# Attention values in two 64-column array tiles, with row sums added up on GpSimd and a new order of maxima

**Profiler page.** The page is one execution under the profiler, slowest core; times in us unless marked ns, Lnnn a source line. Parts: engine busy times, 40 slices in busy tenths (PEclk is TensorE's granted clock), DMA queues, the critical chain, the costliest instruction groups (busy, mean ns, idle before and its releaser), DMA issues.

```text
span 242.1 us, 3727 instructions; the slowest of 8 cores (238.8 to 242.1 us)
## 1 busy us (share of the span) xinstructions
PE 215.7 (89%) x1246; PEld 179.3 (74%) x1246; DVE 178.4 (74%) x429; ACT 113.7 (47%) x261; POOL 103.3 (43%) x86
## 2 busy tenths in 40 slices
PE   0487699897999999999999999999999899989993
PEld 0344599787868985898589858985897599668972
DVE  2899999676986946995699569956896679665244
ACT  2275324364726365536653655456445463616310
POOL 4045080147742874177327723682368128702000
PEclk9999955899799999999999999999999999999999
DMA  6999500458122056206720682047107200400001
GB/s 167 269 336 315 123 3 4 137 170 225 59 65 65 9 134 224 65 3 129 238 65 1 119 249 65 0 120 245 65 3 199 99 1 8 142 0 0 3 0 43
DMA packets 12275, 25.21 MB, mean 104 GB/s; under 512 B 1472, under 2 KB 6880, under 8 KB 12256
## 3 DMA queue, kind: packets, MB, share of 16 engines
q1 hardware_dynamic: 12112, 24.91, 36.1%
q10 hardware_dynamic: 144, 0.07, 0.1%
HBM read 24.67 MB, written 0.29 MB: 103 GB/s over the span
## 4 chain that ended last, share of the span: by engine, by line
PE 46%; DVE 29%; issue 11%; ACT 9%; DMA 3%; DVEq 0%; SPq 0%
PE ps_v L380 10%; DVE qf L776 7%; PE ps_s L366 5%; PE ps_m L338 5%; PE ps_y L444 4%; DVE ksin L738 3%; DVE kcos L739 3%; PE ps_gu L432 3%; PE ps_v L281 3%; PE ps_gu L434 3%; PE ps_gu L433 3%; PE ps_y L419 3%; DVE routing L718 2%; PE ps_m L292 2%; DVE qsin L770 2%
## 5 line engine op out<-in xcount | busy, mean ns | idle before, releaser
L968 POOL TENSOR_TENSOR wlo<-raw,whi 128x512 fp32r<-128x512 f32 x24 | 30.9, 1289 | 44.8 <-ACT whi L604 44.0
L366 PE MATMUL ps_s<-qf,kf 128*128 128x256 f32 (+7 forms) x256 | 43.2, 307 | 0.0
L961 POOL TENSOR_TENSOR kf<-kcos,ksin 64x512 f32<-64x512 f32 x30 | 39.6, 1321 | 3.3
L792 DVE CUSTOM_DVE_ANT_0 ps_m<-ps_m,dmask 128x512 f32<-128x512 f32 x48 | 32.5, 711 | 9.8 <-PE ps_m L338 9.3
L366 PEld LDWEIGHTS ps_s<-qf,kf 128*128 128x128 f32 x256 | 36.8, 193 | 0.7
L957 POOL TENSOR_TENSOR ksin<-ksin,sink 128x512 f32<-128x512 f32 x15 | 19.6, 1306 | 37.7 <-DVE ksin L738 37.3
L380 PE MATMUL ps_v<-prob,vst 128*128 128x128 f32 (+7 forms) x120 | 35.1, 407 | 0.0
L432 PE MATMUL ps_gu<-xhi,whi 128*128 128x256 f32 x96 | 29.2, 304 | 2.2 <-DVE hf L829 2.2
L338 PE MATMUL ps_m<-khi,qhi 128*128 128x512 f32 x48 | 25.1, 558 | 5.5 <-ACT bfold L566 4.5
L433 PE MATMUL ps_gu<-xlo,whi 128*128 128x256 f32 x96 | 28.0, 292 | 0.0
L434 PE MATMUL ps_gu<-xhi,wlo 128*128 128x256 f32 x96 | 28.0, 292 | 0.0
(11 more groups left out here) (138 smaller groups left out, 419.7 us busy)
## 6 DMA issues: line engine op xcount, KB each, us to landing
raw<-in_e SPq DMA_DIRECT2D x24, 384.0 KB, 4.1
raw_a<-in_a SPq DMA_DIRECT2D x8, 512.0 KB, 7.1
raw_b<-in_b SPq DMA_DIRECT2D x8, 480.0 KB, 6.7
routing<-wT_scratch SPq DMA_DIRECT2D x4, 192.0 KB, 3.5
routing<-wT_scratch SPq DMA_DIRECT2D x12, 64.0 KB, 3.9
routing<-wT_scratch SPq DMA_DIRECT2D x8, 96.0 KB, 4.1
routing<-in_xk SPq DMA_DIRECT2D x2, 256.0 KB, 3.7
routing<-in_xk SPq DMA_DIRECT2D x1, 512.0 KB, 7.2
```

The source lines that it names most:

```text
L366: nc.tensor.matmul(ps_s[U % 2][:, at:at + w], kf[b][:, e, keys_of], qf[b][:, e, own], start=at == 0, stop=False, skip_group_check=True)
L792: nc.vector.tensor_tensor_reduce(out=s_ps[:, :], in0=s_ps[:, :], in1=bias, scale=-1.0, scalar=-MASKED, op0=ALU.add, op1=ALU.min, accum_out ...
L961: nc.gpsimd.tensor_tensor(kf[n % 2][HALF[e], e, cols], kcos[HALF[e], cols], ksin[HALF[e], cols], ALU.add).then_inc(k_sum, 1)
L968: nc.gpsimd.tensor_tensor(wlo[s][:, :], raw[s][:, 0:DOWN_AT], whi[s][:, :].bitcast(F32), ALU.subtract).then_inc(expert_lo, 1)
```

**Starting point.**

| | before |
|---|---|
| median of 3 runs | 243.72 us (243.68 to 245.44) |
| profiled execution, its own time | 243.87 us |
| its span, slowest core (core 5) | 242.1 us |
| spans of the 8 cores | 238.8 to 242.1 us |
| mean granted TensorE clock, core 5 | 0.964 |
| TensorE matmuls busy | 215.7 us (89%) |
| TensorE weight loads busy | 179.3 us (74%) |
| VectorE busy | 178.4 us (74%) |
| ScalarE busy | 113.7 us (47%) |
| GpSimd busy | 103.3 us (43%) |
| chain that ended last | PE 46%, DVE 29%, issue 11%, ACT 9%, DMA 3% |

**Task.**

```python
q_c = (q_latent @ wq_nope).reshape(b, t, H, DN)
q_r = (q_latent @ wq_rope).reshape(b, t, H, DR)
v = (kv_latent @ wv_up).reshape(b, t, H, D)
k_c = (kv_latent @ wk_nope).reshape(b, t, H, DN)
k_r = (kv_latent @ wk_rope).reshape(b, t, H, DR)
q_r = apply_rope(q_r, cos, sin)
k_r = apply_rope(k_r, cos, sin)
q = jnp.concatenate([q_c, q_r], axis=-1)
k = jnp.concatenate([k_c, k_r], axis=-1)
scores = jnp.einsum('bthd,bshd->bhts', q, k) * scale
scores = jnp.where(causal[None, None], scores, jnp.finfo(scores.dtype).min)
probs = jax.nn.softmax(scores, axis=-1)
out = jnp.einsum('bhts,bshd->bthd', probs, v).reshape(b, t, H * D)
...
h = jax.nn.silu(g) * u
h = h * masked_w[:, :, None]
out = jnp.einsum('tei,ehi->th', h, w_down_proj)
...
x = x + _L0_attn_ref(xn, ...) + _L0_ffn_ref(xn, ...)
```

**Patch.**

- `values`: the stationary side is now the 64 value columns alone. Each head has matmuls of its own, head 0 into partitions 0 to 63 of the bank and head 1 into 64 to 127. They were interleaved with the maxima and one expert tile; they now stand together, behind maxima 0 and 1 and `fold_b`.
- Row sums: GpSimd adds the `prob` tiles of the eight key tiles into `psum` (`add_probabilities`), unit by unit, and `add_sums` multiplies `psum` with ones, behind the values and into the bank's second half.
- GpSimd's order: the additions stand between the two halves of the key rotation and between the subtractions of the expert weights.
- `scale_values` works on 128 partitions with 256 columns instead of 64 with 512, one multiplication replaces two, and VectorE does it after maxima 0 and 1 instead of after all six.
- `SIDE` has another order (and `side` finds the bank's previous user accordingly); `fold_a` and `take_fold_a` come ahead of the turning of the maxima.

```diff
--- before.py
+++ after.py
@@ -64,7 +64,7 @@
 HALF = [slice(0, 64), slice(64, P)]
 MASK_ROWS = slice(STEP, 2 * STEP)
 
-SIDE = ["FA", "KR0", "KR1", "QR", "QL", "FB"] + [f"MX{u}" for u in range(NMAX)] + ["MT"]
+SIDE = ["KR0", "KR1", "QR", "QL", "MX0", "MX1", "FB", "MX2", "MX3", "MX4", "MX5", "FA", "MT"]
 
 BEFORE = list(range(3))
 GROUP_SLOTS = 4
...
-        qlat_hi, qlat_lo, vst = sb("qlat_hi", [P, 2, QN], F32R), sb("qlat_lo", [P, QN], F32R), sb("vst", [P, KT, P])
+        qlat_hi, qlat_lo, vst = sb("qlat_hi", [P, 2, QN], F32R), sb("qlat_lo", [P, QN], F32R), sb("vst", [P, KT, KVR])
+        ones, psum = sb("ones", [P, KVR]), sb("psum", [P, 2, QN])
...
-        lsum, lrec = wl_flat[0:64, 0:2 * QN], wl_flat[0:64, 2 * QN:2 * QN + 2 * QN // 32]
+        lsum, lrec = wl_flat[:, 0:QN], wl_flat[:, QN:QN + QN // 32]
         lwide = lsum
         on, bfold = sb("on", [P, QN]), sb("bfold", [P, C])
...
@@ -370,36 +373,40 @@
                 pe.wait_ge(mrow_done, KT * p + sum(len(unit) for unit in UNITS[:u + 1]))
                 nc.tensor.matmul(ps_s[U % 2][:, 0:at], aux[:, :], auxm[:, UOFF[u]:UOFF[u] + at], start=False, stop=True, skip_group_check=True).then_inc(st_ready, 1)
 
-            def add_values(p, kt, ps, low, high, start, stop):
+            def add_values(p, kt, ps, low, high, start):
 
                 U = NU * p + next(u for u, unit in enumerate(UNITS) if kt in unit)
-                both = lambda ap: ap.rearrange("p (e q) -> p e q", e=2)
-                of_tile = lambda buffer: both(buffer[:, KOFF[kt]:KOFF[kt] + WIDE[kt]])[:, :, low - STEP * kt:high - STEP * kt]
-                to = both(ps[:, :])[:, :, low:high]
                 pe.wait_ge(exp_done, U + 1)
-                return nc.tensor.matmul(to, vst[:, kt, :], of_tile(prob), start=start, stop=stop, skip_group_check=True)
-
-            def values(p, i):
-                kt = PACK_ORDER[i]
-                if i == 0:
-                    ge(pe, on_done, 2 * p)
-                    if p == 0:
-                        pe.wait_ge(taken, 3)
-                        pe.wait_ge(filled, 2)
-                mm = add_values(p, kt, ps_v, STEP * kt, QN, i == 0, i == KT - 1)
-                if i == KT - 1:
-                    mm.then_inc(val_done, 1)
+                for e in range(2):
+                    at = KOFF[kt] + e * WIDE[kt] // 2 - STEP * kt
+                    nc.tensor.matmul(ps[HALF[e], low:high], vst[:, kt, :], prob[:, at + low:at + high], start=start, stop=True, skip_group_check=True)
+
+            def add_sums(p, ps, low, high):
+
+                pe.wait_ge(added, KT * (p + 1))
+                for e in range(2):
+                    mm = nc.tensor.matmul(ps[HALF[e], QN + low:QN + high], ones[:, :], psum[:, e, low:high], start=False, stop=True, skip_group_check=True)
+                mm.then_inc(val_done, 1)
+
+            def values(p):
+                ge(pe, on_done, p)
+                if p == 0:
+                    pe.wait_ge(taken, 3)
+                    pe.wait_ge(filled, 2)
+                for kt in PACK_ORDER:
+                    add_values(p, kt, ps_v, STEP * kt, QN, kt == PACK_ORDER[0])
+                add_sums(p, ps_v, 0, QN)
 
             def last_values(t):
 
                 p, seen = PAIRS - 1, [kt for kt in PACK_ORDER if STEP * kt < (t + 1) * P]
                 if t == 0:
-                    pe.wait_ge(on_done, 2 * p)
+                    pe.wait_ge(on_done, p)
                 else:
                     pe.wait_ge(gated, IT)
                 for kt in seen:
-                    mm = add_values(p, kt, LAST_V[t], max(STEP * kt, t * P), (t + 1) * P, kt == seen[0], kt == seen[-1])
-                mm.then_inc(val_done, 1)
+                    add_values(p, kt, LAST_V[t], max(STEP * kt, t * P), (t + 1) * P, kt == seen[0])
+                add_sums(p, LAST_V[t], t * P, (t + 1) * P)
...
@@ -503,24 +510,23 @@
                     gate_up(b)
                 scores(p, 4)
                 down(a)
-                fold_b(p)
                 if more:
                     for u in range(2):
                         maxima(n, u)
-
-                    gate_after = 1 if b is not None and p > 0 else KT - 1
-                    for i in range(KT):
-                        values(p, i)
-                        if i < 4:
-                            maxima(n, 2 + i)
-                        if i == gate_after:
-                            gate_up(c)
+                    fold_b(p)
+                    values(p)
+                    for u in range(2, 4):
+                        maxima(n, u)
+                    gate_up(c)
+                    for u in range(4, NMAX):
+                        maxima(n, u)
                     if b is not None:
                         down(b)
-                    turn_maxima(n)
                     if n + 1 < PAIRS:
                         fold_a(n + 1)
+                    turn_maxima(n)
                 else:
+                    fold_b(p)
                     last_values(0)
                     last_values(1)
...
-            nc.scalar.activation(vst[:, :, HALF[0]], ps_v[:, :].rearrange("p (t m) -> p t m", t=KT), ACT.Copy).then_inc(taken, 1)
+            nc.scalar.activation(vst[:, :, :], ps_v[:, :].rearrange("p (t m) -> p t m", t=KT), ACT.Copy).then_inc(taken, 1)
...
@@ -683,10 +689,10 @@
                 if c is not None:
                     half_tanh(c)
                     weights_hi(c + 2)
-                if more:
-                    take_maxima(n)
                 if n + 1 < PAIRS:
                     take_fold_a(n + 1)
+                if more:
+                    take_maxima(n)
 
         @block.vector
         def _(dve):
...
@@ -798,19 +804,16 @@
 
             def scale_values(p, step, ps, first, end):
 
-                both = lambda buffer: buffer.rearrange("p (e q) -> p e q", e=2)[:, :, first:end]
-                blocks = lrec.rearrange("p (e b) -> p e b", e=2)[:, :, first // 32:end // 32]
+                blocks = lrec[:, first // 32:end // 32]
                 dve.wait_ge(val_done, step + 1)
-                nc.vector.transpose(both(lsum), both(ps[HALF[1], :])).then_inc(l_step, 1)
+                nc.vector.transpose(lsum[:, first:end], ps[:, QN + first:QN + end]).then_inc(l_step, 1)
                 dve.wait_ge(l_step, 3 * step + 1)
-                nc.vector.reciprocal(blocks, lsum.rearrange("p (e b n) -> p e b n", e=2, n=32)[:, :, first // 32:end // 32, 0]).then_inc(l_step, 1)
+                nc.vector.reciprocal(blocks, lsum.rearrange("p (b n) -> p b n", n=32)[:, first // 32:end // 32, 0]).then_inc(l_step, 1)
                 dve.wait_ge(l_step, 3 * step + 2)
-                nc.vector.transpose(both(lwide), blocks.rearrange("p e (b o) -> p e b o", o=1).broadcast_to([64, 2, (end - first) // 32, 32])).then_inc(l_step, 1)
+                nc.vector.transpose(lwide[:, first:end], blocks.rearrange("p (b o) -> p b o", o=1).broadcast_to([P, (end - first) // 32, 32])).then_inc(l_step, 1)
                 dve.wait_ge(l_step, 3 * step + 3)
                 ge(dve, out_done, p)
-                for e in range(2):
-                    cols = slice(e * QN + first, e * QN + end)
-                    nc.vector.tensor_tensor(on[HALF[e], first:end], ps[HALF[0], cols], lwide[:, cols], ALU.mult).then_inc(on_done, 1)
+                nc.vector.tensor_tensor(on[:, first:end], ps[:, first:end], lwide[:, first:end], ALU.mult).then_inc(on_done, 1)
 
             def add_tokens(t):
                 dve.wait_ge(k_sum, 4 * PAIRS)
@@ -928,11 +931,12 @@
                 if b is not None:
                     hidden(b)
                 if more:
-                    for u in range(NMAX):
+                    for u in range(2):
+                        maximum(n, u)
+                    scale_values(p, p, ps_v, 0, QN)
+                    for u in range(2, NMAX):
                         maximum(n, u)
                     join_maxima(n)
-                if more:
-                    scale_values(p, p, ps_v, 0, QN)
                     hidden(c)
                     if n + 1 < PAIRS:
                         fold_low(n + 1)
@@ -961,6 +965,22 @@
                         nc.gpsimd.tensor_tensor(kf[n % 2][HALF[e], e, cols], kcos[HALF[e], cols], ksin[HALF[e], cols], ALU.add).then_inc(k_sum, 1)
                         pool.wait_ge(k_sum, 4 * n + 2 * c + e + 1)
 
+            def add_probabilities(p, u):
+
+                for kt in UNITS[u]:
+                    if kt == 0:
+                        continue
+                    of_tile = prob[:, KOFF[kt]:KOFF[kt] + WIDE[kt]].rearrange("p (e q) -> p e q", e=2)
+                    first = prob[:, 0:WIDE[0]].rearrange("p (e q) -> p e q", e=2)
+                    pool.wait_ge(exp_done, NU * p + u + 1)
+                    if kt == 1:
+                        ge(pool, val_done, p)
+                        nc.gpsimd.tensor_copy(psum[:, :, 0:STEP], first[:, :, 0:STEP]).then_inc(added, 1)
+                    else:
```

(38 more changed lines are left out.)

**Predicted.** No single engine bounds a round, but a loop through all of them. The turning 2.3 us later, partly absorbed, counted as 1.5 us in each of seven rounds, 10 us in all: 253.5 us, range 243 to 261.

**Outcome.** Run time went up by 9.4%.

| | before | after |
|---|---|---|
| median | 244.57 us (4 runs, 243.68 to 245.44) | 268.27 us (4 runs, 266.51 to 269.05) |
| ratio after / before | | 1.0936 (95% interval 1.0881 to 1.0991) |
| spans of the 8 cores | 238.8 to 242.1 us | 262.6 to 266.4 us |
| mean granted clock of a core | 0.964 to 0.993 | 0.910 to 0.935 |

The kernel became 9.4% slower, 23.7 us. The page of the profile after, slowest core (core 1): busy times, then the chain that ended last, then three of the costliest groups.

A forecast was written before the change was run, and what follows sets the result against it.

The forecast's parts named there:

- Direction and mechanism: Each round: GpSimd's additions make the sums ready near 144.9 us, TensorE waits over 2.5 us; slower by over 1%, chance 0.77.
- nine instructions for the additions: GpSimd, each round: 1,856 columns with the copy, put at 5.3 us.
- The saving on TensorE: Value matmuls, some 4.4 us a round before: 2.8 us expected for values and sums, saving 1.6 us a round.
- GpSimd keeping up: Rival: GpSimd's slack elsewhere takes the additions; 1.6 us in eight rounds come off, ending near 231 us; faster by over 1%, 0.15.
- the turning 2.3 us later: Behind sums, scaling, four maxima and joining, the turning of the maxima starts near 150.4 us instead of 148.06.
- 1.5 us a round on balance: Loss in each of seven rounds after lighter work behind the turning and some missing subtractions; 10 us in all.
- The sum of durations: Behind 144.9 us: sum matmuls 0.5, scaling 1.8, four maxima 2.8, joining 0.4, up to the turning near 150.4.
- the clock: TensorE behind its wait: the prediction named no clock change and gave it no size; sum matmuls stood at 0.5 us.

**Why the prediction had the direction and missed the size.**

**The main cause.** The change put a result of GpSimd, the row sums, into the loop that carries one round to the next. In rounds 1 to 4 TensorE waited 3.2 us each time for GpSimd's last addition, and the scaling, four of six maxima, their joining and the turning stood behind that wait, in the order of TensorE and VectorE. With all additions kept but nobody waiting for them (and the row sums left out) the kernel took 246.1 us instead of 268.3. With all additions kept and waited for, but the sum matmuls behind the maxima and the expert tile and the scaling behind the maxima, it took 244.4 us, as before the change (ratio 0.9973, interval 0.9935 to 1.0012). So it is mainly the place of the wait that made the kernel slower. The work on GpSimd itself costs less: with neither additions nor wait the kernel took 240.6 us, 5.5 us below the one with additions that nobody waits for.

**Direction and mechanism: right for the repeating rounds.** The prediction said that GpSimd's queue would set when the sums are ready, TensorE would wait over 2.5 us, and the turning of the maxima would come later. Counted from the start of the key rotation, it put the last addition at 16.5 us and the trace has 16.9. It counted nine instructions for the additions where the kernel has eight; its 5.3 us a round for them fit GpSimd's busy time, which grew by 42.7 us in eight rounds. With the last addition moved ahead of one subtraction of expert weights (1.26 us) on GpSimd, the wait fell from 3.2 to 2.2 us and the time to 259.9 us.

**The saving on TensorE: right in size for a round.** Values and sums were put at 2.8 us a round; they took 2.2 and, at full clock, 0.65. With neither additions nor real sums the kernel took 240.6 us, 2% under before; with the sums made on TensorE in the same tiles, rounds 1 to 5 took as long as before. So what the 64-column tiles bring to the time by themselves stays open. The way in which it would have ended faster, GpSimd keeping up, did not come about, since the additions did not have to fit into GpSimd's slack over the round but into the few microseconds behind the last exponential.

**The step that failed: the turning 2.3 us later, 1.5 us a round on balance.** The sum of durations put the turning of the maxima 2.3 us later than before, 22.0 us after the start of the key rotation, and took 0.8 off for lighter work behind it and for rounds with one subtraction less. The trace has the turning 3.9 us later (23.5 us after the rotation, before 19.6). The 0.8 us were indeed absorbed (from the turning to the next rotation 4.1 us instead of 4.9), which fits the fold's eight matmuls (1.00 us): they now stand ahead of the turning instead of behind it. Rounds 1 to 4 became longer by 2.8 to 3.2 us each (medians of the cores). The missing 1.5 us are 0.4 of GpSimd's queue (its three additions in a row took 2.14 us where 1.6 were counted), 0.6 of the sum matmuls, the wait of maxima 4 for its matmul (0.35) and a longer joining (0.2). Rounds 1 to 5 lost 14.2 us where 7.5 were counted.

**The term put at nothing in it: the clock.** The sum took all that TensorE does behind the wait at full clock, without a reason. After an idle stretch of 3.1 us TensorE worked at a granted 0.50 for 2.7 us; the sum matmuls took 1.12 us instead of 0.65, and the expert tile behind them held back maxima 4 and 5. So some 1.0 of the 1.5 us above is the clock's. With the wait filled by matmuls whose result nobody uses the clock stayed at 1.00 and a round took 26.6 us instead of 27.6, although the filling outlasted the wait by 0.4 us. In the kernel after itself, one round of 32 kept the clock at 1.00 behind the same wait and took 26.3 us; the others took 27.3 to 28.7. By that one round, some 1.8 of the 3.1 us that a usual round lost remain when the clock does not fall, and 1.3 are the clock. Before the change TensorE was idle only 0.6 us in such a round (23.9 of 24.5 us busy) and the granted clock was 1.00 throughout. The sum would have needed the question what TensorE does right after its longest wait.

**What lay outside the repeating rounds.** Round 0 lost 4.4 us, where 1.5 were counted, and by another path: TensorE waited 3.5 us for VectorE's copies into the second key buffers and only 0.3 us for the sums (core 0). With the additions made but not waited for it still lost 3.4, with no additions 0.1: there GpSimd's work held up the key rotation and those copies, which ended 2.0 us later. Another 2.4 us came before the first key rotation of pair 1, where nothing was counted, and every variant with the new order had 0.9 to 2.4 there, with or without additions. That it comes from the new order of the side banks in the start of the kernel was not tried. The rest of the kernel lost 1.8 us, where 1.5 were counted for its one round with a turning.

**Not the cause.** With the sums made on TensorE again, and all of the new order kept, the kernel took 252.4 us, some 7 us over before, and these lie at both ends of the kernel; in rounds 1 to 5 it took as long as before (121.6 against 121.3 us). So the new order by itself does not explain the 14.2 us of these rounds.

**What to carry to other kernels.**

An engine that is busy 43% of the span has slack on average and may still have none at the moment when its result is wanted: count its queue from the last input to the first user, and see what stands behind that user in the program order of every engine. If a slow engine's result must be used, put its use as late as the next real need allows, behind work that others wait for; here moving the sum matmuls and the scaling was worth 24 us. And where a change makes TensorE wait, look up in a trace at what clock it worked behind a wait of that length: here the fall behind waits of 3.2 us added 1.0 us and more to a round of 27.6, and the sum had it at nothing.

**What the runs showed of the hardware.**

- Two heads in separate halves of the array do overlap: 32 matmuls in tiles of 64 columns for a round's values took 2.2 us where the same columns in full tiles had taken some 4.4.
- After 3.1 us without a matmul the granted clock was 0.50 for 2.7 us. In 32 rounds with a wait of 3.2 to 3.3 us the clock fell in 31; in ten of the 32 the sum matmuls directly behind the wait still ran in 0.65 us and, but for the one round that kept 1.00, the clock fell only later (on core 2 some 2 us after TensorE had begun again). With waits of 2.2 us it fell in 21 of 32 rounds.
- VectorE's copies of 64x1024 elements within SBUF took 1.64 and 1.48 us beside GpSimd's rotation and additions, and 0.69 and 0.68 us where GpSimd was idle during the first and began a subtraction only within the second. An earlier cast of the same shape took 0.76 us beside the rotation. The Trainium skill, GPSIMD Engine Reference, Specifications, names SBUF interfaces shared with VectorE, with contention when VectorE runs in a mode with two ports or reads two SBUF inputs. The trace agrees in direction for the two copies.
- GpSimd's addition of 448 columns took 1.13 us and of 384 columns 1.00 us, close to what its subtraction of 512 columns (1.29 us) implied.
